# A GELU recurrence of 1024 steps: no stops between its segments, experts in slots of 14 steps, the next LayerNorm inside the last 30 steps, fillers of 320 columns

## The chip, the cores and the metric

The kernel runs on one core of a Trainium2 chip. The metric is the device time of one execution in microseconds (us). The core's engines are TensorE (PE, with its weight loads shown apart as PEld), VectorE (DVE), ScalarE (ACT), GpSimd (POOL) and SyncE (SP, which here issues transfers). Each engine runs its own queue of instructions in order; they meet by semaphores.

## The reference, cut to what matters

The input x has 2 sequences of 1024 tokens of 128 numbers. Two layers run one after the other, each a mixer and a mixture of experts with a LayerNorm ahead and a residual around. The part that the change touches is the second layer's mixer, a recurrence over time, together with the first layer's 16 routed experts, which the kernel computes beside it:

```python
def step(h, bu_t):                      # 1024 steps, one after the other
    h_new = gelu(h @ A.T + bu_t)
    return h_new, h_new @ C.T
# bu = layernorm(x) @ B.T ; out = layernorm(ys) * gamma + beta ; x = x + out
# x itself needs the first layer's experts:
# x = x + sum over experts of weight * (silu(x @ gate) * (x @ up)) @ down
```

So the inputs of step t need the experts' sum for token t, and each step needs the one before it.

## The kernel before, in words

Four parts run one after the other, with a barrier of all engines between them: the first mixer, the grouped experts (whose last part computes the experts for the first 256 tokens of each sequence only), the recurrence `gelu_recurrence`, and the second layer's attention and experts.

`gelu_recurrence` cuts the 1024 steps into four segments of 256 (`SEG`). While a segment's steps run, the experts for the tokens of the next segment are computed in between: one product, one gate or one addition per step, in slots of 16 steps per expert (`SLOT`; the offsets GATE, TANH, UP, GATED, HIDDEN, DOWN, ADD say in which steps of a slot each kind of operation stands). In the last segment the finished segments get their second LayerNorm (`finished_step`) in the same way.

One step on the engines, for both sequences at once (tiles of 128 x 2): the state is held as two fp16 parts, h1 (early) and h2 (the rest). TensorE adds A times h1 in two parts (L857, L858) to the sum of the step, runs a filler of 256 columns (`spare`, L816, a product whose result nobody reads), adds A times hq to the *guess* of the step (L863), and last adds A times h2 (L866). ScalarE makes three GELUs: the early one from the guess into h1 (L765), one of the full sum into hall (L769) and the same as fp16 into hq (L771). VectorE makes h2 = hall - h1 (L1001). The guess for step t uses hq of step t-1, so that h1 is there before the full sum is. After L866 TensorE does an expert's product (L832 gate and up, L838 down) or two more fillers.

The input part B times the normalised x is put into the sums' banks ahead of the steps, for 32 steps at a time (`inputs`, L809): four products of 32 columns, two of them in each of two steps in a row, at steps 14, 15, 46 and 47 of every 64. An fp32 product stands in the trace as two instructions.

At the end of a segment the recurrence stops: VectorE takes the mean and variance of the next segment's four tiles (L906, then fifteen small operations in a chain, then L910), TensorE transposes them (L844), ScalarE copies them (L756), TensorE makes the first four input products, and the steps go on. GpSimd copies the next segment's tiles of x (and the experts' weights for its tokens) into xc and cc, on which the experts' additions work, and adds beta (L787 to L799).

Of the kernel before, what the change touches and what calls it, by code (L numbers as in the profile page):

```python
# [7 lines left out]
F16 = mybir.dt.float16  # L8
# [6 lines left out]
P = 128  # L15
# [622 lines left out]
def gelu_recurrence(nc, own, a, m, ps):  # L638
# [18 lines left out]
    SLOT = RING // WR  # L657
    ROUNDS = SEG // RING
    GATE, TANH, UP, GATED, HIDDEN, DOWN, ADD = 0, 2, 4, 3, 7, 10, 12
# [3 lines left out]
    gb = sb("c_gb", [P, 2, D])  # L663
    h1 = sb("c_h1", [P, RING, B], F16)
    h2 = sb("c_h2", [P, RING, B], F16)
    hall = sb("c_hall", [P, B, T])
    xc = sb("c_xc", [P, 4, D])
    cc = sb("c_cc", [P, 4, E0])
    hq = sb("c_hq", [P, RING, B], F16)
    nx = sb("c_nx", [P, 4, D])  # L670
    nxT = sb("c_nxT", [P, B, SEG + RING])
# [8 lines left out]
    dve, nx_done, nxT_ps, nxT_done, xc_in = (sem("c_" + n) for n in ("dve", "nx", "nxT_ps", "nxT", "xc"))  # L680
    zero, split, h1_done, hf_done, h2_done, z_ps = (sem("c_" + n) for n in
                                                         ("zero", "split", "h1", "hf", "h2", "z"))
# [5 lines left out]
    cv = comb[:].rearrange("p (b c q) e -> p c b q e", b=B, q=SEG // P)  # L688
    pairs = lambda t: t[:].rearrange("p (b q) d -> p b q d", b=B)
# [8 lines left out]
    GUESSED = tuple(range(SEGS))  # L698
    EARLY = [SEG * c + s for c in GUESSED for s in range(SEG)]

# [9 lines left out]
    GUESS = 64  # L710

    def chunks(engine, begin, turn, end):

        for c in range(SEGS - 1):
            begin(c)
            for r in range(ROUNDS):
                turn(c, r, "experts")
            end(c)
        begin(SEGS - 1)
        for r in range(ROUNDS - 1):  # L720
            turn(SEGS - 1, r, "finished")
        turn(SEGS - 1, ROUNDS - 1, None)

    with nc.Block() as block:
# [25 lines left out]
        def _(act):  # L750
            nc.scalar.preload_act_table(ACT.Gelu)

            def begin(c):

                act.wait_ge(nxT_ps, c + 1)
                nc.scalar.copy(nxT[:, :, 0:SEG], ps[0][:].rearrange("p (b t) -> p b t", b=B)).then_inc(nxT_done, 1)  # L756

            def turn(c, r, beside):
                steps = c * SEG + r * RING
                tiles = c * (4 * E0) + r * (4 * WR)  # L760
                for s in range(RING):
                    t = steps + s
                    if t in EARLY:
                        act.wait_ge(guess_ps, EARLY.index(t) + 1)
                        nc.scalar.activation(h1[:, s, :], guess(s), ACT.Gelu, scale=1.0 / ZSCALE).then_inc(h1_done, 1)  # L765
# [965 lines left out]
```

## Time and profile before

| | us |
|---|---|
| median of 3 runs | 1476.27 (1475.41 to 1478.3) |
| the profiled execution, its own time | 1472.48 |
| its span | 1470.7 |
| the part of `gelu_recurrence`, barrier to barrier | 206.2 to 931.9 |
| first early GELU (L765) of the four segments | 218.4, 396.2, 573.9, 756.9 |
| the last early GELU | 923.6 |
| stretches of it in which TensorE's granted clock is 0.50 | 206.4 to 226.8, 390.7 to 404.3, 568.2 to 598.8, 749.1 to 759.3 |

How to read it: a time such as 860.91 is counted from the start of the span. The granted clock is the share of 2.4 GHz that TensorE got; 1.00 and 0.50 are its two levels here. In the timeline a row has start, duration, engine, line, operation, and what is written from what; in brackets how long the engine had been idle and which instruction's signal ended that. Durations of TensorE's rows hold their way through the array, so that starts, not ends, tell its pace.

### The profile page before, as it was taken

The numbers are of one execution on the slowest core, as the hardware profiler recorded it, in microseconds if no ns is written. First come the engines' busy times: TensorE is split into PE (matmuls) and PEld (weight loads), VectorE is DVE, ScalarE is ACT, GpSimd is POOL, SyncE is SP. The second block draws the span as 40 slices with busy tenths as digits, with TensorE's granted clock in tenths as the row PEclk, the third lists the DMA queues.
The fourth block names the chain that finished last, engine by engine and source line by source line (L and its number), as shares of the span: only waits on it lengthen the run. The fifth ranks groups of instructions, "written<-read, shape, count | busy, mean of one in ns | idle before, by whom it ended". The sixth has DMA issues, their size and how long they took to land. (4 is left out here: it accounts for less than half of the span.)

```text
span 1470.7 us, 32969 instructions
## 1 busy us (share of the span) xinstructions
PE 1330.5 (90%) x12368; PEld 871.8 (59%) x12388; DVE 871.3 (59%) x2773; ACT 788.2 (54%) x3896; POOL 86.1 (6%) x144
## 2 busy tenths in 40 slices
PE   5789879999899998999989999798888888889999
PEld 3565448888688887888866666323333333225776
DVE  5886864545455454454544442798898888832333
ACT  2101115665456663566645555378787878874333
POOL 0450000000000000000000000400000000000000
PEclk9999989999899997899989999899999999987999
DMA  2001120001000000000000000000000000000001
GB/s 51 1 1 33 33 63 18 23 18 50 12 23 18 23 18 18 18 18 23 7 2 2 2 2 2 15 1 1 2 2 1 2 1 1 2 1 1 22 14 37
DMA packets 19130, 21.38 MB, mean 15 GB/s; under 512 B 3800, under 2 KB 17696, under 8 KB 18976
## 3 DMA queue, kind: packets, MB, share of 16 engines
q1 hardware_dynamic: 18144, 18.56, 4.4%
q8 instruction: 94, 1.54, 0.4%
q10 hardware_dynamic: 832, 0.79, 0.2%
q14 instruction: 60, 0.49, 0.1%
HBM read 18.29 MB, written 1.05 MB: 13 GB/s over the span
## 5 line engine op out<-in xcount | busy, mean ns | idle before, releaser
L816 PE MATMUL banks<-c_A 128*128 128x256 f16 x1920 | 429.8, 274 | 0.0
L1001 DVE TENSOR_TENSOR c_h<-c_hall,c_h 128x2 f16<-128x2 f32 x1024 | 164.1, 160 | 377.9 <-ACT c_hall L769 377.9
L765 ACT ACTIVATE c_h<-banks 128x2 f16<-128x2 f32 x1024 | 176.4, 172 | 294.0 <-PE banks L863 294.0
L1474 DVE TENSOR_REDUCE d_mx<-banks 128x2 f32<-128x1024 f32 x256 | 302.0, 1219 | 39.7 <-PE banks L1361 34.3
L1227 ACT ACTIVATE d_ex<-banks 128x512 f32<-128x512 f32 x512 | 265.2, 605 | 58.8 <-PE banks L1386 58.8
L832 PE MATMUL banks<-xT,wt 128*128 128x128 f32 x768 | 189.2, 330 | 0.0
L863 PE MATMUL banks<-c_hq,c_A 128*128 128x2 f16 x1023 | 180.5, 176 | 0.0
L866 PE MATMUL banks<-c_h,c_A 128*128 128x2 f16 x1024 | 180.3, 176 | 0.0
L1386 PE MATMUL banks<-d_qm,d_rows 32*128 32x512 bf16 x512 | 134.3, 389 | 48.8 <-ACT d_ex L1227 40.7
L857 PE MATMUL banks<-c_h,c_A 128*128 128x2 f16 x1024 | 178.0, 174 | 0.0
L769 ACT ACTIVATE c_hall<-banks 128x2 f32<-128x2 f32 x1024 | 177.0, 173 | 0.0
L771 ACT ACTIVATE c_hq<-banks 128x2 f16<-128x2 f32 x1023 | 172.5, 169 | 0.0
L858 PE MATMUL banks<-c_h,c_A 128*128 128x2 f16 x1024 | 167.4, 163 | 0.0
L816 PEld LDWEIGHTS banks<-c_A 128*128 128x128 f16 x1920 | 154.1, 96 | 0.0
L857 PEld LDWEIGHTS banks<-c_h,c_A 128*128 128x128 f16 x1024 | 105.5, 103 | 68.4 <-ACT c_h L765 64.3
L1400 PE MATMUL banks<-d_ex,d_vs 128*32 128x256 f32 x2048 | 142.7, 398 | 0.0
L832 PEld LDWEIGHTS banks<-xT,wt 128*128 128x128 f32 x768 | 125.5, 205 | 0.0
L866 PEld LDWEIGHTS banks<-c_h,c_A 128*128 128x128 f16 x1024 | 100.7, 98 | 38.5
L863 PEld LDWEIGHTS banks<-c_hq,c_A 128*128 128x128 f16 x1023 | 97.8, 96 | 34.8
L858 PEld LDWEIGHTS banks<-c_h,c_A 128*128 128x128 f16 x1024 | 103.2, 101 | 2.5
L1386 PEld LDWEIGHTS banks<-d_qm,d_rows 32*128 32x128 bf16 x512 | 35.2, 91 | 113.5 <-ACT d_ex L1227 93.9
L1361 PE MATMUL banks<-d_rows 32*128 32x512 bf16 x512 | 89.6, 383 | 4.6 <-DVE d_mx L1474 3.7
(249 smaller groups left out, 1685.8 us busy)
## 6 DMA issues: line engine op xcount, KB each, us to landing
wt<-in_moe SPq DMA_DIRECT2D x64, 192.0 KB, 2.4
e_wt<-in_moe SPq DMA_DIRECT2D x8, 256.0 KB, 2.6
x<-in_x SPq DMA_DIRECT2D x4, 256.0 KB, 4.4
out_dram<-x SPq DMA_DIRECT2D x4, 256.0 KB, 2.3
d_sel<-in_sel SPq DMA_DIRECT2D x1, 768.0 KB, 5.9
wo_rep<-in_WoT ACTq DMA_DIRECT2D x8, 64.0 KB, 4.9
b_wsh<-in_moe SPq DMA_DIRECT2D x2, 192.0 KB, 3.1
ident<-in_ident ACTq DMA_DIRECT2D x1, 64.0 KB, 2.7
```

What stands on the lines that cost most here:

```text
L765: nc.scalar.activation(h1[:, s, :], guess(s), ACT.Gelu, scale=1.0 / ZSCALE).then_inc(h1_done, 1)
L769: nc.scalar.activation(hall[:, :, t], full(s), ACT.Gelu, scale=1.0 / ZSCALE).then_inc(hf_done, 1)
L771: nc.scalar.activation(hq[:, s, :], full(s), ACT.Gelu, scale=1.0 / ZSCALE).then_inc(hq_done, 1)
L816: nc.tensor.matmul(ps[6 - 2 * (s // HALF)][:, 2 * P:4 * P], A12[:, 0, :], A12[:].rearrange("p k d -> p (k d)"), start=False, stop=True, sk ...
L832: nc.tensor.matmul(ps[2 * up + i // 2][:, P * (i % 2):P * (i % 2) + P], wt[:, j, int(up), :], xT[:, bass.ds(t, P)], start=True, stop=True) ...
L857: nc.tensor.matmul(z, A12[:, 1, :], h1[:, prev, :], start=False, stop=True, skip_group_check=True)
L858: nc.tensor.matmul(z, A12[:, 0, :], h1[:, prev, :], start=False, stop=True, skip_group_check=True)
L863: nc.tensor.matmul(guess(s), A12[:, 0, :], (hq if t - 1 in EARLY else h1)[:, prev, :], start=False, stop=True, skip_group_check=True).then ...
L866: nc.tensor.matmul(z, A12[:, 0, :], h2[:, prev, :], start=False, stop=True, skip_group_check=True).then_inc(z_ps, 1)
L1227: nc.scalar.activation(ex[:, op % NE, :], slot(EXPS[op])[:], ACT.Exp, scale=0.5).then_inc(slot_out, 1)
L1386: nc.tensor.matmul(slot(use)[:], rows[r:r + 32, 1, n, at:at + P], qm[r:r + 32, g % 2, :], start=True, stop=True, tile_position=(r, 0)).the ...
L1474: nc.vector.tensor_reduce(mx[:, g % 2, kh, tile, 2 * heads:2 * heads + 2], banks[:, pair(use):pair(use) + 2, :], AX, ALU.max).then_inc(pai ...
```

## The change

- The four segments' steps become one loop of 1024 without a stop. The LayerNorm of the next segment's tiles is taken apart and put into steps 225 to 251 of the segment, one operation per step (`norm_step`); four transposes stand in steps 244 to 247, their copies, now by VectorE, in steps 247 to 250.
- The input products come one per step, each with a filler of 128 columns, and only in steps that hold no expert's product (`FEED`); the first four of a segment stand in steps 252 to 255 of the segment before.
- An expert's slot has 14 steps in place of 16, and its additions begin at its step 11 in place of 12 (the last one so falls on step 0 of the next slot). They work on x and comb in place of the copies xc and cc. GpSimd has nothing to do any more: VectorE adds beta, at step 2 of four slots of each segment.
- The filler ahead of the guess product has 320 columns in place of 256. The fillers after L866 stay two of 256 in steps without other work (one in steps with a transpose, and none beside the finished segments' products).
- At the start, 16 products of 128 x 512 that nobody reads stand ahead of the first transposes, and two behind them.

```diff
-    SLOT = RING // WR
-    GATE, TANH, UP, GATED, HIDDEN, DOWN, ADD = 0, 2, 4, 3, 7, 10, 12
+    SLOT = 14
+    GATE, TANH, UP, GATED, HIDDEN, DOWN, ADD = 0, 2, 4, 3, 7, 10, 11
+    LN_STATS = SLOT * E0 + ADD + 4 - SLOT
+    LN_NORM = LN_STATS + 4 + MOMENTS
+    LN_TURN, LN_COPY, LN_INPUT = LN_NORM + 1, LN_NORM + 4, SEG - 4
+    def place(q, at):
+        u, i = (q - at) // SLOT, (q - at) % SLOT
+        return (u, i) if 0 <= u < E0 and i < 4 else None
+    BETA_AT = [SLOT * u + 2 for u in range(1, 5)]
+    def busy(q):
+        return any(place(q, at) for at in (GATE, UP, DOWN))
+    FEED = {}
+    for c in range(SEGS):
+        for h in range(SEG // HALF):
+            own_steps = range(HALF * h + 2, HALF * h + HALF)
+            if h == SEG // HALF - 1:
+                free = range(LN_INPUT, SEG) if c + 1 < SEGS else ()
+            else:
+                free = [q for q in own_steps if (q % HALF >= 8 if c == SEGS - 1 else not busy(q))][:4]
+            for n, q in enumerate(free):
+                FEED[SEG * c + q] = (h + 1, n)
-    GUESS = 64
+    GUESS, FILL = 64, 320
...
# TensorE
-            pe.wait_ge(zero, 2)
-            pe.wait_ge(split, 1)
+            def feed(half, n):
+                par, early = n // 2, n % 2
+                bank = 4 + 2 * (half % 2) + (par + early) % 2
+                if half % (SEG // HALF) == 0 and n == 0:
+                    pe.wait_ge(nxT_done, 4 * (half // (SEG // HALF)) + 4)
+                nc.tensor.matmul(ps[bank][:, GUESS * early:GUESS * early + HALF], wABC[:, 1, :], ...)
+            def spare(s, n):
+                nc.tensor.matmul(ps[6 - 2 * (s // HALF)][:, P:P + n], A12[:, 0, :], fill[:, 0:n], ...)
+            def idle_product():
+                nc.tensor.matmul(ps[7][:], ident[:], xT[:, 0:CH], start=True, stop=True)
+            for _ in range(16):
+                idle_product()
+            for i in range(4):
+                pe.wait_ge(nx_done, i + 1)
+                nc.tensor.transpose(ps[0][:, P * i:P * i + P], nx[:, i, :], ident[:]).then_inc(nxT_ps, 1)
+            for _ in range(2):
+                idle_product()
+            pe.wait_ge(split, 2)
+            for n in range(4):
+                feed(0, n)
+            for t in range(T):
...
+                spare(s, FILL)
...
+                if t in FEED:
+                    half, n = FEED[t]
+                    feed(c * (SEG // HALF) + half, n)
+                    spare(s, P)
+                elif c < SEGS - 1:
+                    expert_product(c, q)
+                    if not busy(q):
+                        spare(s, 2 * P)
+                        if not LN_TURN <= q < LN_TURN + 4:
+                            spare(s, 2 * P)
+                    if LN_TURN <= q < LN_TURN + 4:
+                        i = q - LN_TURN
+                        pe.wait_ge(nx_done, 4 * c + 4 + i + 1)
+                        nc.tensor.transpose(ps[i][:, 0:P], nx[:, i, :], ident[:]).then_inc(nxT_ps, 1)
...
# VectorE
+            for t in range(T):
+                c, q, s = t // SEG, t % SEG, t % RING
+                ve.wait_ge(hf_done, t + 1)
+                nc.vector.tensor_tensor(h2[:, s, :], hall[:, :, t], h1[:, s, :], ALU.subtract).then_inc(h2_done, 1)
+                if c < SEGS - 1:
+                    expert_step(c, q)
+                    norm_step(c, q)
+                    beta_step(c, q)
...
-            def end(c):
-                ve.wait_ge(added, c * (4 * E0) + (4 * E0 + 4))
-                norm(c + 1, Chain(ve, dve, c * NORM + LINKS), [xc[:, i, :] for i in range(4)])
```

## Rows read from the trace of the kernel before

**Rows 1.** The page: its first line, the span.

```profile
span 1470.7 us, 32969 instructions
```

**Rows 2.** Instructions of line 765: duration min/median/max, first and last start, shapes.

```profile
L765 ACT ACTIVATE c_h<-banks x1024: 167/172/174, 218.4 to 923.6; 128x2 f16<-128x2 f32 x171
```

**Rows 3.** Timeline of one quiet step (start, us, engine, line, operation, [idle <-releaser]).

```profile
860.91 0.18 PE L866 MATMUL banks<-c_h,c_A 128*128 128x2 f16 x1
861.13 0.17 ACT L769 ACTIVATE c_hall<-banks 128x2 f32<-128x2 f32 x1
861.20 0.17 ACT L771 ACTIVATE c_hq<-banks 128x2 f16<-128x2 f32 x1
861.28 0.27 PE L816 MATMUL banks<-c_A 128*128 128x256 f16 x1
861.34 0.16 DVE L1001 TENSOR_TENSOR c_h<-c_hall,c_h 128x2 f16<-128x2 f32 x1 [0.22 <-ACT c_hall L769]
861.42 0.18 PE L863 MATMUL banks<-c_hq,c_A 128*128 128x2 f16 x1
861.55 0.18 PE L866 MATMUL banks<-c_h,c_A 128*128 128x2 f16 x1
```

**Rows 4.** Timeline, ScalarE, an early GELU 41 steps before the last.

```profile
897.45 0.17 ACT L765 ACTIVATE c_h<-banks 128x2 f16<-128x2 f32 x1 [0.27 <-PE banks L863]
```

**Rows 5.** Timeline, ScalarE, the early GELUs round the first stop.

```profile
386.48 0.17 ACT L765 ACTIVATE c_h<-banks 128x2 f16<-128x2 f32 x1 [0.27 <-PE banks L863]
...
396.19 0.17 ACT L765 ACTIVATE c_h<-banks 128x2 f16<-128x2 f32 x1 [2.28 <-PE banks L863]
```

**Rows 6.** Timeline, TensorE, two feed steps and a step beside an expert's product.

```profile
250.45 0.18 PE L866 MATMUL banks<-c_h,c_A 128*128 128x2 f16 x1
250.49 0.38 PE L816 MATMUL banks<-c_A 128*128 128x256 f16 x2
250.71 0.53 PE L809 MATMUL banks<-c_nxT,c_w 128*128 128x32 f32 x4
251.07 0.17 PE L857 MATMUL banks<-c_h,c_A 128*128 128x2 f16 x1
...
251.26 0.16 PE L866 MATMUL banks<-c_h,c_A 128*128 128x2 f16 x1
...
252.06 0.16 PE L866 MATMUL banks<-c_h,c_A 128*128 128x2 f16 x1
...
252.72 0.18 PE L866 MATMUL banks<-c_h,c_A 128*128 128x2 f16 x1
...
253.07 0.18 PE L857 MATMUL banks<-c_h,c_A 128*128 128x2 f16 x1
```

**Rows 7.** Windows: stretch, its length, busy by engine, granted clock, DMA.

```profile
109.30:121.40 12.10, 12.07 (x28) 5.38 (x29) 10.38 (x52) 0.00 (x0) 0.00 (x0) 1.00 0.34 100
206.40:226.80 20.40, 11.70 (x82) 9.74 (x82) 9.84 (x48) 5.08 (x34) 2.26 (x4) 0.50 0.18 56
568.20:598.80 30.60, 28.35 (x209) 23.77 (x210) 10.41 (x56) 9.80 (x86) 0.79 (x2) 0.50 0.03 8
```

**Rows 8.** Timeline: dense products of the stage before; start of this stage, ScalarE.

```profile
109.33 12.26 PE L458 MATMUL banks<-xT,ident 128*128 128x512 f32 x28 [1.63 <-PEq L192]
...
206.18 1.28 ACT L751 ACT_TABLE_LOAD   x1 [3.79 <-PEq L421]
...
218.42 0.17 ACT L765 ACTIVATE c_h<-banks 128x2 f16<-128x2 f32 x1 [2.28 <-PE banks L863]
...
219.35 0.17 ACT L765 ACTIVATE c_h<-banks 128x2 f16<-128x2 f32 x1 [0.63 <-PE banks L863]
```

**Rows 9.** Timeline, VectorE, the normalisation of four tiles at the first stop.

```profile
391.64 1.11 DVE L910 TENSOR_SCALAR c_nx<-c_xc,c_small 128x128 f32<-128x128 f32 x4
```

**Rows 10.** Timeline, ScalarE, early GELUs of two steps behind the feed steps.

```profile
252.24 0.17 ACT L765 ACTIVATE c_h<-banks 128x2 f16<-128x2 f32 x1 [0.50 <-PE banks L863]
...
252.84 0.17 ACT L765 ACTIVATE c_h<-banks 128x2 f16<-128x2 f32 x1 [0.31 <-PE banks L863]
```

More of the change, by code:

```diff
@@ L751, in _ @@
             nc.scalar.preload_act_table(ACT.Gelu)
[L753 to L765, printed above, removed]
-                    act.wait_ge(z_ps, t + 1)
-                    if t not in EARLY:
-                        nc.scalar.activation(h1[:, s, :], full(s), ACT.Gelu, scale=1.0 / ZSCALE).then_inc(h1_done, 1)
-                    nc.scalar.activation(hall[:, :, t], full(s), ACT.Gelu, scale=1.0 / ZSCALE).then_inc(hf_done, 1)
-                    if t in EARLY and t + 1 in EARLY:
-                        nc.scalar.activation(hq[:, s, :], full(s), ACT.Gelu, scale=1.0 / ZSCALE).then_inc(hq_done, 1)
-                    if beside == "experts" and s % SLOT in (TANH, TANH + 2):
-                        q = (s % SLOT - TANH) // 2
-                        act.wait_ge(gate_ps, tiles + (4 * (s // SLOT) + 2 * q + 2))
-                        nc.scalar.activation(th[:, 2 * q:2 * q + 2, :].rearrange("p i c -> p (i c)"), ps[q][:, 0:2 * P],
-                                             ACT.Tanh, scale=0.5).then_inc(th_done, 2)
@@ L779, in _ @@
[L779 to L799 removed]
+            act.wait_ge(nxT_ps, 4)
@@ new lines, in _ @@
+            nc.scalar.copy(nxT[:, :, 0:SEG], ps[0][:].rearrange("p (b t) -> p b t", b=B)).then_inc(nxT_done, 4)
+            for t in range(T):
+                c, q, s = t // SEG, t % SEG, t % RING
+                act.wait_ge(guess_ps, t + 1)
+                nc.scalar.activation(h1[:, s, :], guess(s), ACT.Gelu, scale=1.0 / ZSCALE).then_inc(h1_done, 1)
+                act.wait_ge(z_ps, t + 1)
+                nc.scalar.activation(hall[:, :, t], full(s), ACT.Gelu, scale=1.0 / ZSCALE).then_inc(hf_done, 1)
+                if t + 1 < T:
+                    nc.scalar.activation(hq[:, s, :], full(s), ACT.Gelu, scale=1.0 / ZSCALE).then_inc(hq_done, 1)
+                gate = place(q, TANH) if c < SEGS - 1 else None
+                if gate and gate[1] in (0, 2):
+                    u, k = gate[0], gate[1] // 2
+                    act.wait_ge(gate_ps, 4 * (E0 * c + u) + 2 * k + 2)
+                    nc.scalar.activation(th[:, 2 * k:2 * k + 2, :].rearrange("p i c -> p (i c)"), ps[k][:, 0:2 * P],
+                                         ACT.Tanh, scale=0.5).then_inc(th_done, 2)
@@ L886, in _ @@
-            chunks(nc.tensor, begin, turn, lambda c: None)
+            def feed(half, n):
[3 more added lines that the diff above has]
+                    pe.wait_ge(nxT_done, 4 * (half // (SEG // HALF)) + 4)
+                nc.tensor.matmul(ps[bank][:, GUESS * early:GUESS * early + HALF], wABC[:, 1, :],
+                                 nxT[:].rearrange("p b t -> p t b")[:, bass.ds(HALF * (half % (SEG // HALF)) + par, HALF // 2, step=2), :],
+                                 start=(par == 0), stop=True, skip_group_check=True)
```

258 lines of the change are left out of this document (107 added, 151 removed).

## The prediction

> **What bounds the kernel now.** I read the profile in this order: the span, where the recurrence lies in it, one quiet step, and then each place where a step is longer than a quiet one. The span is 1470.7 us [rows 1], and the run that was profiled took 1472.48, 3.8 us less than the median of the runs shown (1476.27). The recurrence is the stretch between the first and the last of the 1024 early GELUs of line 765: 218.4 to 923.6, 705.2 us [rows 2], nearly half the span. The change touches this stretch and the 12 us before it, and nothing else.
>
> A quiet step is a closed ring, and the reader is to see that no engine in it is short of time [rows 3]. The last product of the state (L866) starts at 860.91, the GELU that reads it (L769) at 861.13, the subtraction of it on VectorE (L1001) at 861.34, and the next L866 at 861.55: three hops of 0.21, 0.64 together. The precise pace follows from a quiet stretch at the end: early GELU 982 (counted from 0) is at 897.45 [rows 4] and the last at 923.6, 41 intervals in 26.15 us, 0.638 each. 1023 intervals at that pace would be 652.7 us. The recurrence holds 705.2 - 652.7 = 52.5 us more. Three things make them up.
>
> The three stops between segments: the early GELU goes from 386.48 to 396.19 without a step between [rows 5], 9.71 where 0.64 is due. Three stops of that length lose 27.2 us.
>
> The feed steps: where two input products are issued in one step, TensorE becomes the bound. The L866 of three steps in a row are at 250.45, 251.26, 252.06 and 252.72, 2.27 us for what is 1.91 at the quiet pace [rows 6]: 0.36 lost at each pair of feed steps. There are 8 pairs in a segment, 7 in the last, 31 in all: 11.2 us.
>
> The clock: it stands at 0.50 (the lower level, 1.2 GHz) for 20.4 us round the start and again after each stop, 30.6 us the longest time [rows 7]; elsewhere in the stretch it is at 1.00. 14.1 us are left for it, and the size fits: a step at the lower level takes 219.35 - 218.42 = 0.93 [rows 8], 0.29 more; the first low stretch holds 226.8 - 218.4 = 8.4 us of steps, 9 of them, the third (first early GELU at 573.9) 24.9 us or 27: 36 steps, 10 us, and the other two, shorter, the rest.
>
> **The change part by part.** *No stops.* The LayerNorm of the next segment moves into steps 225 to 251, one operation per step, and its four input products into steps 252 to 255. 27.2 us go, if these operations fit beside the ring. VectorE: the subtraction (L1001, 0.16) is due every 0.638, and an operation of 128 columns is 0.28 (L910, four in 1.11 [rows 9]), so 0.2 us of each step stay empty; a step has one such operation, as now. TensorE is where a new wait stands in front of the ring: in steps 244 to 247 the transpose waits for the normalised tile that VectorE makes one step earlier, and the next step's two products (L857, L858) are queued behind it. VectorE starts the tile some 0.5 to 0.6 after L866 (0.43 to L1001 and a part or all of its 0.16 [rows 3]), and it takes 0.28: 0.78 to 0.88, that is 0.14 to 0.24 into the next step. A transpose is one instruction where an expert's product of the same size is two in 0.35 [rows 6], so I take 0.16. L857 starts 0.30 to 0.40 into the step. Beside an expert's product it starts at 0.35 already (252.72 to 253.07 [rows 6]) without harm. Price: nothing to 0.02 per step, 12 steps: 0 to 0.3 us.
>
> *Feeds one at a time.* A new feed step holds one input product and a filler of 128 columns in place of two fillers of 256 or an expert's product, and the feed steps are those in which no expert's product falls. From rows 6: four instructions of input products cost 251.07 - 250.71 = 0.36, two cost 0.18 to 0.22, a filler of 128 columns 0.06 (two of 256 in 250.71 - 250.49 = 0.22), so L857 would come some 0.33 after L866, before the 0.35 of an expert's step. All 11.2 us go.
>
> *No low clock inside.* The stops that precede the low stretches are gone; TensorE has work in every step of the 1024. 14 us go.
>
> *Experts in 14 steps, additions from step 11.* The same 12 x 16 x 3 products, gates and additions in fewer steps. The addition in step 11 now waits for a product issued in the same step 11: TensorE issues it right after L866 and frees itself 0.35 later, VectorE comes to it at 0.5. Even a wait of 0.1 would end before the next subtraction at 1.07. Nothing. The next expert's first product needs two additions that are by then two steps old. GpSimd's copies and additions go to VectorE's empty step 2 (0.28). Weights are requested at the same events, three experts (27 us) ahead. Nothing.
>
> *Fillers of 320 columns.* 64 columns more, 0.43 ns each (two fillers of 256 in 0.22 [rows 6]): 0.027 in every step. In a quiet step the filler starts at 861.28 and the guess product L863, which waits for the third GELU (861.20 + 0.17), at 861.42 [rows 3]: 0.14 for a filler that keeps TensorE 0.137. It just fits. But there is a second ring: guess product, early GELU, L857, filler, next guess product. Behind the feed steps it runs at its own pace, 252.24 to 252.84, 0.60 to 0.61 [rows 10]; with 0.027 more it is 0.633 against 0.638. That holds, with 5 ns to spare. A step in which it is pushed back (the expert's first product, the transposes) won't catch up quickly, but a late guess meets the main ring only where it costs more than some 0.06. I price it at 0 to 5 ns a step, 0 to 5 us, and take 1 us for this and the transposes together.
>
> *Start.* Sixteen dense products of 512 columns now stand before the first transpose. Instructions of the same kind ran at the start of the stage before, 28 of them, the first start to the last end in 12.26 us [rows 8], the last reaching 0.2 over the pace: 0.43 each. Sixteen products are 32 of them: 13.7 us. From 206.2, where the other engines begin [rows 8], they end at 219.9. Then four transposes (0.16 each, 0.6), two more products (1.7, the copy to SBUF beside them), four input products (0.2 each, 0.8) and 0.4 to the first early GELU (filler 0.14, hop 0.21, small products): 223.4 against 218.42, +5.0. Here the change costs something. The clock has two ends: in the kernel before it is low from 206.4 [rows 7], 0.2 us after the new products begin. At the lower level throughout they would take 13.7 us more; the row nearest in kind, L458 after a stop of 1.63 us [rows 8], ran at the upper level throughout [rows 7]. I allow two of sixteen at the lower level: +1.7, so +6.7, and keep 0 and 13.7 for the range.
>
> The page "TensorE: Matmul & The Clock Gate" of the Trainium skill (Part 1) says that "the default state is throttled, and activity releases the throttle". By it the dense products would hold or soon regain the upper level and the sum would be some 1.7 us lower; the trace agrees only in part, since after the second stop TensorE was busy 28.35 of 30.60 us at the lower level [rows 7].
>
> **Sum.** Recurrence -52.5 + 1, start +6.7: -44.8 us. Against the profiled run that is 1427.7, against the median 1431.5. The low stretches differ in length from stop to stop (10 to 31 us), so part of the 3.8 us between the two may go with them: I take 1430.
>
> **The rivals.** *The second ring takes over.* If the filler of 320, with the signals round it, costs 10 to 20 ns more than its columns, every step takes 0.643 to 0.653: +5 to +15, 1435 to 1445. For it speaks the margin of 5 ns; against it, that quiet steps leave the filler its time.
>
> *The clock falls inside the recurrence.* Ten times four feed steps stand in a row (seven in the last segment, one at the end of each other), and these hold the least work for TensorE. If the clock fell at half of them for 10 us each, 11 steps x 0.29 (with the longer filler 0.34) x 5 = 19 us: 1449. Against: no row shows it fall while steps run, only when TensorE stands. The same mechanism is the one that ends on the other side: in place of -45 it needs 45 / 0.34 = 132 steps at the lower level, an eighth of all. If it fell at all ten places and stayed low for the 24.9 us of steps seen after the second stop, that is 249 us or 260 steps, +88: 1518.
>
> *The stops stay in another form.* If a transpose or the first feed of a segment waited for VectorE's chain (a wait placed too early), the ring would stand there. The chain now has one step of 0.638 per link where it takes 0.2, so I see no link that is late; at 3 us a boundary it would be 1439.
>
> *A cold start.* All sixteen products at the lower level: 1442.
>
> **How the numbers follow.** Forecast as summed, 1424 to 1435: 0.66. Second ring: 0.12. Clock falling, not often: 0.08; often enough to be slower than before: 0.03. A stop left: 0.04. Cold start: 0.05. Better than 1424: 0.02. The range runs from 1424 to 1446: it leaves out the clock's cases and little else. A measurement of this kernel can tell 0.2% (3 us) from no change. Faster by more than that: 0.95; within it: 0.02; slower: 0.03. The predicted time is 1430.
>
> **What would show it.** The early GELU from first to last in 653 to 655 us where it is now 705.2, no gap over 1 us in it, L866 every 0.638 in feed steps too; the clock at 1.00 from the first step to the last; the first early GELU at 223 to 225. It is wrong if L863 starts later than 0.05 after the third GELU's end and takes L866 with it (second ring), if the clock is 0.50 anywhere between the first step and the last, or if L857 waits for a transpose.

## The result, and the profile after

The kernel before took 1476.90 us (median of 4 runs, 1475.41 to 1478.30), the changed kernel 1421.34 us (1421.72, 1433.12, 1420.95, 1419.64). The ratio is 0.9641, with a 95% interval of 0.9588 to 0.9694: faster. In a second sitting the unaltered changed kernel took 1429.05 us (1431.67, 1434.37, 1424.39, 1426.43) beside 1478.46, ratio 0.9663 [0.9627, 0.9698]. The forecast of 1430 is a ratio of 0.9687 against 1476.27, inside both intervals; its range of 1424 to 1446 began 2.7 us above the median of the first sitting.

The profiled run of the changed kernel took 1421.72 us. Its page begins as follows; the second line is the granted TensorE clock in tenths, 40 slices of the span:

```profile
span 1419.9 us, 32662 instructions
...
PEclk9899999999999999999999999999999999998999
```

In the changed kernel's numbering the early GELU of line 765 is L767, the fourth product of the step (L866) is L845, the guess product (L863) L842, the pair L857, L858 is L837, L838, the filler (L816) L794, an input product (L809) L788, the subtraction (L1001) L1003; the operation that makes a normalised tile (L910) is L948, and the transposes of these tiles are L860; the new dense products are L819. An expert's products are now L809 and L814. The second and third GELU of a step are still L769 and L771. The first row is that of all early GELUs (min/median/max in ns, first and last start), as [rows 2]:

```profile
L767 ACT ACTIVATE c_h<-banks x1024: 172/172/173, 225.5 to 878.5; 128x2 f16<-128x2 f32 x171
```

And this is the recurrence as one window of each kernel, before and then after (stretch, length, busy time of PE, PEld, DVE, ACT, POOL, then the granted clock, the DMA share and GB/s):

```profile
218.40:923.60 705.20, 687.48 (x7471) 539.74 (x7471) 329.30 (x1845) 394.00 (x3168) 5.78 (x10) 0.96 0.05 16
```

```profile
225.50:878.50 653.00, 653.00 (x7286) 515.27 (x7286) 334.65 (x1873) 377.63 (x3166) 0.00 (x0) 1.00 0.06 17
```

The 1024 steps now take 653.0 us, 0.638 each, at a clock of 1.00 throughout, with no gap for TensorE. The span divides so (us; "barrier" is where ScalarE loads its table, 206.18 in [rows 8]):

| part | before | after | difference | forecast |
|---|---|---|---|---|
| start of the span to the barrier | 206.18 | 208.27 | +2.1 | 0 |
| barrier to the first early GELU | 12.24 | 17.21 | +5.0 | +6.7, of which 5.0 at the upper clock |
| first to last early GELU | 705.20 | 653.01 | -52.2 | -51.5 |
| last early GELU to the end | 547.05 | 541.45 | -5.6 | 0 |

The first and the last part run the same code in both kernels, and yet they moved by 3.5 us together. That became the main question. What the parts hold of the lower clock goes the same way: 13.7 us before and 20.5 after ahead of the barrier, 38.9 and 25.0 behind the last early GELU, none of it after the change between the first and the last early GELU, where it was 63.0 before.

First the steps themselves. Feed steps on TensorE: two steps that hold an input product each, then one beside an expert's product, up to the start of the next (start, us, engine, line, operation):

```profile
230.43 0.18 PE L845 MATMUL banks<-c_h,c_A 128*128 128x2 f16 x1
230.47 0.39 PE L788 MATMUL banks<-c_nxT,c_w 128*128 128x32 f32 x2
...
230.77 0.18 PE L837 MATMUL banks<-c_h,c_A 128*128 128x2 f16 x1
...
231.07 0.18 PE L845 MATMUL banks<-c_h,c_A 128*128 128x2 f16 x1
...
231.71 0.18 PE L845 MATMUL banks<-c_h,c_A 128*128 128x2 f16 x1
231.75 0.47 PE L814 MATMUL banks<-wt,c_hid 128*128 128x128 f32 x2
232.05 0.17 PE L837 MATMUL banks<-c_h,c_A 128*128 128x2 f16 x1
...
232.35 0.18 PE L845 MATMUL banks<-c_h,c_A 128*128 128x2 f16 x1
```

L845 starts every 0.64, where [rows 6] had 0.81 and 0.80. L837 comes 0.34 after L845 beside an input product, and 0.34 beside an expert's. At the end of a segment, with the transposes, and on VectorE (DVE) the tile that the first of them reads:

```profile
380.93 0.34 DVE L948 TENSOR_SCALAR c_nx<-x,c_small 128x128 f32<-128x128 f32 x1
...
381.07 0.18 PE L845 MATMUL banks<-c_h,c_A 128*128 128x2 f16 x1
381.11 0.27 PE L794 MATMUL banks<-c_fill,c_A 128*128 128x256 f16 x1
...
381.32 0.33 PE L860 MATMUL banks<-ident,c_nx 128*128 128x128 f32 x1
...
381.49 0.17 PE L837 MATMUL banks<-c_h,c_A 128*128 128x2 f16 x1
...
381.71 0.18 PE L845 MATMUL banks<-c_h,c_A 128*128 128x2 f16 x1
...
382.37 0.18 PE L845 MATMUL banks<-c_h,c_A 128*128 128x2 f16 x1
...
383.01 0.18 PE L845 MATMUL banks<-c_h,c_A 128*128 128x2 f16 x1
...
383.68 0.18 PE L845 MATMUL banks<-c_h,c_A 128*128 128x2 f16 x1
```

The transpose waits a little for its tile: the filler ahead of it keeps TensorE until 381.22 by its columns, the tile is done at 381.27, the transpose starts at 381.32. L837 follows 0.42 after L845, a little behind the 0.30 to 0.40 that the prediction gave. Two of the four intervals are 0.66 to 0.67 in place of 0.638: some 0.06 us a boundary, 0.2 for the three boundaries. The rest of a step, late in the stretch, as [rows 3]:

```profile
860.81 0.17 ACT L771 ACTIVATE c_hq<-banks 128x2 f16<-128x2 f32 x1
...
860.90 0.30 PE L794 MATMUL banks<-c_fill,c_A 128*128 128x320 f16 x1
...
861.04 0.17 PE L842 MATMUL banks<-c_hq,c_A 128*128 128x2 f16 x1
```

The filler begins 0.14 ahead of the guess product and takes 0.137 at the pace of the prediction, so it ends just as the guess product starts. That is 0.06 after the third GELU's end (860.98), where [rows 3] had 0.05: it just fits, as forecast.

### The profile page after: what moved, and what is told of

The parts are those of the page before. It is cut to its first block and busy times, and to the rows that moved or that the text cites. A ratio compares the mean times of both kernels' runs of the same rounds, so it can differ in the third digit from the quotient of the medians.

```text
span 1419.9 us, 32662 instructions
## 1 busy us (share of the span) xinstructions
PE 1308.1 (92%) x12220; PEld 856.3 (60%) x12240; DVE 875.4 (62%) x2801; ACT 772.1 (54%) x3893; POOL 78.1 (6%) x130
## 5 line engine op out<-in xcount | busy, mean ns | idle before, releaser
L794 PE MATMUL banks<-c_fill,c_A 128*128 128x320 f16 (+1 forms) x1760 | 421.4, 282 | 0.0
L1003 DVE TENSOR_TENSOR c_h<-c_hall,c_h 128x2 f16<-128x2 f32 x1024 | 164.5, 161 | 327.9 <-ACT c_hall L769 327.9
L767 ACT ACTIVATE c_h<-banks 128x2 f16<-128x2 f32 x1024 | 176.5, 172 | 277.5 <-PE banks L842 273.2
L845 PE MATMUL banks<-c_h,c_A 128*128 128x2 f16 x1024 | 181.6, 177 | 0.0
L809 PE MATMUL banks<-xT,wt 128*128 128x128 f32 x768 | 179.1, 315 | 0.0
L837 PE MATMUL banks<-c_h,c_A 128*128 128x2 f16 x1024 | 178.3, 174 | 0.0
L769 ACT ACTIVATE c_hall<-banks 128x2 f32<-128x2 f32 x1024 | 177.5, 173 | 0.0
L842 PE MATMUL banks<-c_hq,c_A 128*128 128x2 f16 x1023 | 171.0, 167 | 0.0
L771 ACT ACTIVATE c_hq<-banks 128x2 f16<-128x2 f32 x1023 | 170.9, 167 | 0.0
L838 PE MATMUL banks<-c_h,c_A 128*128 128x2 f16 x1024 | 167.2, 163 | 0.0
L794 PEld LDWEIGHTS banks<-c_fill,c_A 128*128 128x128 f16 x1760 | 158.7, 102 | 0.0
L837 PEld LDWEIGHTS banks<-c_h,c_A 128*128 128x128 f16 x1024 | 97.8, 96 | 66.8 <-ACT c_h L767 51.1
L1399 PE MATMUL banks<-d_ex,d_vs 128*32 128x256 f32 x2048 | 137.8, 387 | 0.2 <-ACT d_ex L1226 0.2
L845 PEld LDWEIGHTS banks<-c_h,c_A 128*128 128x128 f16 x1024 | 97.7, 95 | 39.9
L809 PEld LDWEIGHTS banks<-xT,wt 128*128 128x128 f32 x768 | 119.2, 195 | 0.0
L842 PEld LDWEIGHTS banks<-c_hq,c_A 128*128 128x128 f16 x1023 | 97.5, 95 | 29.3
L838 PEld LDWEIGHTS banks<-c_h,c_A 128*128 128x128 f16 x1024 | 100.6, 98 | 0.0
```

What stands on the lines that cost most here:

```text
L769: nc.scalar.activation(hall[:, :, t], full(s), ACT.Gelu, scale=1.0 / ZSCALE).then_inc(hf_done, 1)
L771: nc.scalar.activation(hq[:, s, :], full(s), ACT.Gelu, scale=1.0 / ZSCALE).then_inc(hq_done, 1)
L794: nc.tensor.matmul(ps[6 - 2 * (s // HALF)][:, P:P + n], A12[:, 0, :], fill[:, 0:n], start=False, stop=True, skip_group_check=True)
L809: nc.tensor.matmul(ps[2 * bool(up) + i // 2][:, P * (i % 2):P * (i % 2) + P], wt[:, u % WR, int(bool(up)), :], xT[:, t:t + P], start=True, ...
L837: nc.tensor.matmul(z, A12[:, 1, :], h1[:, prev, :], start=False, stop=True, skip_group_check=True)
L838: nc.tensor.matmul(z, A12[:, 0, :], h1[:, prev, :], start=False, stop=True, skip_group_check=True)
```

## The experiments

My theory: a step is set by the ring of three hops, anything else in it is hidden up to a margin that the filler nearly uses up; the stops, the feeds in pairs and the low clock behind the stops are what the kernel before paid, and the parts around the recurrence have nothing to do with the change. The rivals: that the longer filler itself carries the gain (or costs some), that the dense products hold the clock at the start, and that the stops or the feeds cost nothing by themselves. Each run was measured beside the kernel before on the same chip: at 1464.60 us for the first four kernels, 1476.61 for the next four, 1478.46 for the last four. What fillers and dense products write is read by nothing.

**The size of the filler.** 256 columns and 384 columns in place of 320:

```diff
-    GUESS, FILL = 64, 320
+    GUESS, FILL = 64, 256
```

> The changed kernel with the filler ahead of the guess product at 256 columns, as before the change. Theory (two rings: the main one of 0.638 us sets the pace, the guess ring is 0.634 with 320 columns and 0.607 with 256): the 1024 steps take 653 us from first to last early GELU, as with 320; only the guess product starts 0.027 earlier in steps where TensorE is late. The transposes' steps (0.74 and 0.66 in the changed kernel) come out up to 0.03 shorter. Rival (the longer filler is what keeps the clock up): the granted clock falls to 0.50 somewhere between first and last step, and each such step costs 0.29. Second question, for all runs: the part behind the last early GELU has the same code everywhere. It took 547.0 us before the change and 541.4 after. If that gap is chance in the clock of that part, the runs here scatter over about 540 to 548, along with the time at the lower clock in it; if the change brought it, all kernels with the change stay at 541 to 542.

> The changed kernel with a filler of 384 columns. Theory (two rings): the guess ring becomes 0.634 + 0.027 = 0.661 and takes over from the main one of 0.638: 0.023 more in each of the 1023 intervals, 653 becomes 676 us, and the whole time rises by 23 to 24. Rival (TensorE has slack for any filler of this size, the pace comes from the main ring alone): 653, no change. Second rival (the guess ring adds to the main one rather than replacing it): 653 + 1023 x 0.055 = 709.

With 256 the recurrence took 652.91 us, no different from 653.0, at a clock of 1.00 in the profiled run:

```profile
223.80:876.80 653.00, 653.00 (x7287) 520.02 (x7287) 335.00 (x1873) 400.63 (x3166) 0.00 (x0) 1.00 0.06 17
```

The longer filler neither gives nor costs anything here while the steps run. With 384 it took 674.66, 21.65 more. The second ring sets the pace then, as a step and the early GELUs of the kernel with 384 columns show:

```profile
399.88 0.18 ACT L771 ACTIVATE c_hq<-banks 128x2 f16<-128x2 f32 x1
...
400.05 0.32 PE L794 MATMUL banks<-c_fill,c_A 128*128 128x384 f16 x1
...
400.21 0.16 PE L842 MATMUL banks<-c_hq,c_A 128*128 128x2 f16 x1
...
400.42 0.17 ACT L767 ACTIVATE c_h<-banks 128x2 f16<-128x2 f32 x1 [0.36 <-PE banks L842]
...
401.08 0.17 ACT L767 ACTIVATE c_h<-banks 128x2 f16<-128x2 f32 x1 [0.36 <-PE banks L842]
```

The third GELU ends at 400.06, and the guess product comes 0.15 later, where the filler ends by its columns (400.05 + 0.165). The steps are 0.66 each. That is the 0.633 of the prediction plus 64 columns of 0.43 ns (0.661), so the second ring exists, it is priced rightly, and at 320 columns it is by this sum 5 ns short of taking over. The whole stretch came out 1 us below the 676 expected, and far from the 709 of the rings adding up. Times: 1442.14 us (1433.86, 1450.43), ratio 0.984 [0.9763, 0.9916], and 1441.52 (1444.30, 1438.73), 0.9835 [0.979, 0.9881]. The kernel with 256 columns did not keep the changed kernel's time although its recurrence is as fast: its tail (the part from the last early GELU to the end) took 555.33 in the profiled run, outside the 540 to 548 that I had expected of chance, and by their mean clocks its other run had some 55 us more at the lower level, at places that no trace shows.

**The dense products at the start.** Seven before the transposes and one behind them in place of sixteen and two; and none at all:

```diff
-            for _ in range(16):
+            for _ in range(7):
...
-            for _ in range(2):
+            for _ in range(1):
```

> The changed kernel with 7 dense products in place of 16 ahead of the first transposes, and 1 in place of 2 behind them. Theory (the 16 products alone set the start: the normalised tiles are ready 6.2 us after the barrier, the split weights 7.8 us, and 7 products end after 6.0): the first early GELU comes 9.0 us after the barrier's first instruction on ScalarE in place of 17.2, the clock stays at 1.00, and the kernel is 8 us faster than the changed one. Rival (9 products less are too few to hold the clock over the wait for the split weights): the first 10 to 25 us of steps run at 0.93 to 0.96 a step, 3 to 8 us are given back, and the gain is 0 to 5 us.

> The changed kernel without any dense product at the start. Theory (dense products buy the clock): the first early GELU comes some 9.5 to 10.5 us after the barrier in place of 17.2, but the granted clock is 0.50 for 10 to 30 us of the first steps, each 0.29 to 0.34 longer: 3 to 9 us given back, 0 to 4 us faster than the changed kernel, and slower than with 7 products. Rival (the steps bring the clock up by themselves at once, the longer filler helping): low for under 5 us of steps, 6 us faster than the changed kernel.

In the changed kernel the start looks so on TensorE:

```profile
208.30 13.97 PE L819 MATMUL banks<-xT,ident 128*128 128x512 f32 x32 [1.59 <-PEq L421]
...
222.55 1.88 PE L819 MATMUL banks<-xT,ident 128*128 128x512 f32 x4
224.27 0.98 PE L788 MATMUL banks<-c_nxT,c_w 128*128 128x32 f32 x8
```

and with seven products:

```profile
207.23 6.25 PE L819 MATMUL banks<-xT,ident 128*128 128x512 f32 x14 [1.59 <-PEq L421]
...
214.96 1.08 PE L788 MATMUL banks<-c_nxT,c_w 128*128 128x32 f32 x8 [0.18 <-DVE c_A L900]
```

Seven give a start of 9.07 us in place of 17.21, as worked out, and the clock stays at 1.00 through a recurrence of 653.21:

```profile
216.30:869.50 653.20, 653.20 (x7286) 515.30 (x7286) 335.00 (x1873) 378.31 (x3166) 0.00 (x0) 1.00 0.06 17
```

So eight of the 17 us bought nothing in this run. Without any the start is 10.04 us, and then the kernel without dense products is at the lower clock for 71.7 us, the recurrence 22.4 us longer at 675.45:

```profile
207.30:279.00 71.70, 67.33 (x484) 55.13 (x485) 28.81 (x151) 23.15 (x209) 0.00 (x0) 0.50 0.09 25
279.00:890.60 611.60, 611.60 (x6821) 479.43 (x6821) 311.26 (x1750) 352.52 (x2958) 0.00 (x0) 1.00 0.06 16
```

I had expected 3 to 9 us of it: my price came from the 20.4 us of the kernel before [rows 7]. The mechanism held, the size did not. Times: 1422.45 us (1427.63, 1426.84, 1417.89, 1418.06), ratio 0.9695 [0.9651, 0.9738], and 1446.81 (1445.87, 1447.75), 0.9871 [0.9831, 0.9912]. The 8 us that I had expected of seven products in the whole time don't show against the 1421.34 of the changed kernel, in another sitting; in the profiled run the tail hides them, 556.34 against 541.45. The two last kernels below give the cleaner comparison.

**The stops put back.** LayerNorm, transposes, copies and input products of the next segment all behind the last step of a segment, everything else as changed; and the same with 36 fillers while VectorE works:

```diff
-                if t in FEED:
+                if t in FEED and q < LN_INPUT:
...
+                    if q == SEG - 1:
+                        for i in range(4):
+                            pe.wait_ge(nx_done, 4 * c + 4 + i + 1)
+                            nc.tensor.transpose(ps[i][:, 0:P], nx[:, i, :], ident[:]).then_inc(nxT_ps, 1)
+                        for n in range(4):
+                            feed((c + 1) * (SEG // HALF), n)
...
-                    norm_step(c, q)
+                    if q == SEG - 1:
+                        for k in range(LN_STATS, LN_COPY + 4):
+                            norm_step(c, k)
```

```diff
                     if q == SEG - 1:
+                        for _ in range(36):
+                            spare(s, FILL)
                         for i in range(4):
```

> The changed kernel with the three stops put back: the LayerNorm of the next segment, its transposes, copies and first four input products all stand behind step 255 of the segment, one after the other; the rest stays. Theory (sum of the prediction): each stop costs 9.1 to 9.6 us of gap between two early GELUs, 27 to 29 in all, and the granted clock falls to 0.50 after each, for 2 to 25 us of steps (0.29 to 0.34 more each, 1 to 8 us): the stretch from first to last early GELU goes from 653 to 685 to 705 us. Rival (the denser steps bring the clock up at once, the clock was no part of the gain): 680 to 682, and the clock is low only inside the gaps.

> The same as stops_back, with 36 fillers of 320 columns (0.14 us each, 5 us) on TensorE while VectorE does the LayerNorm chain. Theory (a stop costs its chain and, apart from that, the clock): the gaps stay at 9 to 9.6 us or get shorter by what the transposes and input products gain at the upper level (1 to 1.5 us), the clock stays at 1.00, and the stretch is 653 + 3 x (7.5 to 9.1) = 676 to 681 us. The difference to stops_back is the price of the clock. Rival (the clock falls all the same, TensorE being idle for the copies): as stops_back.

With idle stops: 1539.45 us (1533.06, 1545.85), ratio 1.0422 [1.0318, 1.0525], slower than the kernel before. The recurrence took 767.02, 114 us more than in the changed kernel, where I had expected 685 to 705 in all. The first stop and the step behind it, then the three stretches at the lower clock:

```profile
386.85 0.17 ACT L767 ACTIVATE c_h<-banks 128x2 f16<-128x2 f32 x1 [0.27 <-PE banks L842]
...
395.53 0.17 ACT L767 ACTIVATE c_h<-banks 128x2 f16<-128x2 f32 x1 [8.31 <-PE banks L842]
...
396.51 0.17 ACT L767 ACTIVATE c_h<-banks 128x2 f16<-128x2 f32 x1 [0.69 <-PE banks L842]
```

```profile
390.30:584.90 194.60, 192.90 (x1400) 158.41 (x1400) 73.49 (x376) 65.96 (x610) 0.00 (x0) 0.50 0.05 14
625.80:697.50 71.70, 68.57 (x492) 56.13 (x493) 28.43 (x147) 22.87 (x211) 0.00 (x0) 0.50 0.04 12
820.40:834.10 13.70, 11.30 (x79) 8.43 (x80) 5.54 (x30) 2.71 (x27) 0.00 (x0) 0.50 0.00 1
```

The stops themselves cost 3 x (8.68 - 0.638) = 24.1 us, near the 27.2 of the three in the kernel before. The other 90 are about 270 steps at 0.97 where 0.638 is due. With TensorE kept busy through the stops the recurrence took 673.73, a little under the 676 to 681 expected: three gaps of 7.65 (21.0 us), the clock at 1.00, nothing else:

```profile
227.80:901.50 673.70, 672.31 (x7412) 526.14 (x7412) 338.28 (x1873) 377.81 (x3166) 0.00 (x0) 1.00 0.06 16
```

So the stop and the clock behind it are two separate prices, 21 to 24 us and, by the difference of the two kernels, 767.02 - 673.73 - 3 x (8.68 - 7.65) = 90 us. Time 1444.12 us (1448.48, 1439.76), 0.9776 [0.9705, 0.9847].

**The inputs in pairs.** Two input products in a step again, behind two fillers of 256, in half as many steps:

```diff
-                    feed(c * (SEG // HALF) + half, n)
-                    spare(s, P)
+                    spare(s, 2 * P)
+                    spare(s, 2 * P)
+                    if n < 2:
+                        feed(c * (SEG // HALF) + half, 2 * n)
+                        feed(c * (SEG // HALF) + half, 2 * n + 1)
```

> The changed kernel with the input products put back into pairs: of the four feed steps the first two hold two input products each behind two fillers of 256 columns, the other two hold the two fillers alone. Theory (0.36 us lost at each pair of such steps, now with a filler 0.027 longer): 31 pairs, 0.36 to 0.45 each: the stretch goes from 653 to 664 to 667 us. Rival (what cost the time before was that such a step also stood beside an expert's product): under 3 us, 653 to 656.

The recurrence took 665.98, as expected: 13.0 us more, or 0.42 for each of 31 pairs of such steps. Its steps on TensorE:

```profile
246.43 0.18 PE L845 MATMUL banks<-c_h,c_A 128*128 128x2 f16 x1
246.47 0.38 PE L794 MATMUL banks<-c_fill,c_A 128*128 128x256 f16 x2
246.68 0.53 PE L788 MATMUL banks<-c_nxT,c_w 128*128 128x32 f32 x4
247.05 0.17 PE L837 MATMUL banks<-c_h,c_A 128*128 128x2 f16 x1
...
247.27 0.16 PE L845 MATMUL banks<-c_h,c_A 128*128 128x2 f16 x1
...
248.09 0.16 PE L845 MATMUL banks<-c_h,c_A 128*128 128x2 f16 x1
```

L837 waits behind the two products until 0.62 after L845, and the steps take 0.84 and 0.82. The prediction's 11.2 us came from the same sum with the filler of 256. Time 1444.57 us (1450.18, 1438.95), 0.9779 [0.9688, 0.987].

**No fillers at all** in the steps:

```diff
         def spare(s, n):
+            return
```

> The changed kernel without any filler in the steps (the dense products at the start stay). Theory (fillers hold the clock, nothing else): the granted clock falls to 0.50 inside the steps and stays there for most of them; a step is then bound by the ring with slower products or by TensorE, 0.70 to 0.78 us, and the stretch from first to last early GELU takes 700 to 790 us in place of 653. Rival (the products of the steps alone are enough): 650 to 655.

1487.69 us (8 runs, 1474.50 to 1489.95), ratio 1.0061 [1.0021, 1.0101]. The recurrence is one long stretch at the lower clock:

```profile
225.40:932.40 707.00, 665.41 (x5529) 573.98 (x5528) 335.42 (x1873) 361.06 (x3165) 0.00 (x0) 0.50 0.05 15
```

Without the fillers the clock falls 2.3 us behind the first early GELU, with no stop ahead of it, and stays down to the end of the stretch; with them it fell in no profiled run while steps ran. The steps take 0.69 in place of 0.638. All that the change gains in the recurrence (-52.2) is lost again by +54.0 if they are left out.

**The part behind the recurrence.** Up to here the part from the last early GELU to the end, the same code in all, had taken between 540 and 559 us. Two runs of unaltered code, one of each kernel, and then two changed kernels with fillers of 512 columns in the last stretch of the attention (25 of them in the trace, not 18 as the expectation says), of which the second also has seven dense products at the start:

```diff
+                if t >= ALL_UNITS + 2:
+                    if t == ALL_UNITS + 2:
+                        pe.wait_ge(pair_out, MAXIMA[ALL_UNITS - 1] + 1)
+                    nc.tensor.matmul(ps[pair(0) + 1][:], idb[:], part[:, 0, 0:CH], start=True, stop=True)
```

> The changed kernel once more, unaltered. Theory (what the forecast missed is chance in the clock of the part behind the last early GELU, whose code is the same in all kernels): the stretch up to the last early GELU repeats within 0.5 us (17.2 us of start, 653.0 us of steps), while the part behind it comes out anywhere from 540 to 556 us, with the time at 0.50 in it from 20 to 60 us; the whole times scatter over 1418 to 1436. Rival (the change shortened that part): it repeats at 541 to 542.

> The kernel before the change once more. Theory (chance in the clock): the part behind the last early GELU is not 547.0 again but again somewhere in 540 to 556, and the low stretches behind the start and the three stops have other lengths than 8.4, 8.1, 24.9 and 2.4 us of steps, so the 705.2 us from first to last early GELU change by some us too (700 to 712). Rival (both are properties of the kernel): 547 and 705 within 1 us.

> The changed kernel with one filler product of 512 columns per unit in the last 18 units of the second layer's attention, where the products for the maxima have ended and TensorE is emptier; nothing else. Theory (the scatter comes from the clock there: the way from the last maximum to the output projection was 31.7 us without low clock in it and 43.8 with 27 us of it): the clock stays at 1.00 there, this way takes 31.5 to 33 us in every run, the part behind the last early GELU 540 to 545, and the whole times lie within 1416 to 1424. Rival (that way is set by something else and the clock only goes along with it): it still takes up to 44 us, or the fillers stand in the way and it takes over 34 at 1.00.

> The changed kernel with 7 and 1 dense products at the start in place of 16 and 2, and with the fillers of tail_fill. Theory: both gains add up: 8.1 us less than tail_fill, 1408 to 1416 us, and 5 to 20 us less than the changed kernel. Rival (7 products keep the clock up only in some runs): like tail_fill in some runs, with steps at 0.95 after the start.

The tail of the changed kernel, run again, took 554.76 where the first profiled run had 541.45, with 59.0 us at the lower clock in it; its start took 17.21 and its recurrence 653.15, as the first time. So the change didn't shorten the tail. In the kernel before, run again (one run, 1472.21 us), the tail took 548.93 and the recurrence 702.04: its low stretches had other lengths, so the gain of 52.2 in the recurrence holds some 3 us of chance too.

The scatter sits mostly in one stretch, from the last of the attention's maxima to its output projection. The windows of it in the profiled runs of before, before again, after, after again, the kernel with 384 columns, and the one with fillers in the tail:

```profile
1297.03:1336.44 39.41, 31.68 (x263) 11.96 (x261) 2.36 (x6) 24.50 (x48) 1.22 (x5) 0.74 0.00 1
```

```profile
1297.78:1334.54 36.76, 29.33 (x263) 11.40 (x260) 2.36 (x6) 24.50 (x48) 1.22 (x5) 0.81 0.00 1
```

```profile
1251.01:1284.08 33.07, 25.60 (x263) 10.89 (x261) 2.36 (x6) 24.51 (x48) 1.22 (x5) 0.95 0.00 1
```

```profile
1250.19:1294.02 43.83, 36.16 (x263) 12.37 (x260) 2.36 (x6) 24.51 (x48) 1.22 (x5) 0.61 0.00 1
```

```profile
1274.97:1306.64 31.67, 24.20 (x262) 10.41 (x260) 2.36 (x6) 24.50 (x48) 1.22 (x5) 1.00 0.00 1
```

```profile
1254.29:1289.73 35.44, 32.92 (x288) 12.70 (x285) 2.36 (x6) 24.51 (x48) 1.23 (x5) 1.00 0.00 1
```

In the first five the instructions are the same, and VectorE's and ScalarE's busy times as well; TensorE is without work for 7.4 to 7.7 us in all five, so what differs is how long its own instructions take. Length follows clock: 31.67 at 1.00, 33.07 at 0.95, 36.76 at 0.81, 39.41 at 0.74, 43.83 at 0.61. The time at the lower clock in the longest is 2 x (1 - 0.61) x 43.83 = 34 us, which costs 43.83 - 31.67 = 12.2: 0.36 us for each us at the lower clock. Between the first profiled runs of before and after, this stretch is 6.3 us shorter (39.41 to 33.07), more than the whole 5.6 of the table. With fillers the clock holds at 1.00, but they take 3.8 us themselves (35.44 against 31.67): my expectation of 31.5 to 33 missed, and what I had named as a rival, over 34 at 1.00, came.

Those two kernels took 1425.83 us (1427.43, 1421.66, 1427.71, 1424.22), ratio 0.9637 [0.9612, 0.9661], and 1417.19 (1416.94, 1414.07, 1419.57, 1417.44), 0.9586 [0.9563, 0.9609]. The unaltered changed kernel had 1429.05 in the same sitting, 3 us more at the median, but the intervals of the two ratios overlap: that the fillers in the tail gain anything is not shown. The four runs differ by 6 us in place of 10. The last kernel is 8.6 us below the one with fillers in the tail alone, where the shorter start is worth 8.1 by the traces (9.08 against 17.21). So the start's gain is shown in whole times too. Both kernels came out above what I had expected, 1416 to 1424 and 1408 to 1416.

The same slope stands in whole runs. Each run has a mean granted clock, and 2 x (1 - clock) x span is its time at the lower level. The eight runs of the changed kernel go from 1419.64 us (clock 0.986, 40 us low) to 1434.37 (0.975, 72 us low); 23 runs of the kernel before beside the experiments go from 1462.30 (0.964, 105 us low) to 1480.95 (0.951, 145 us low). A straight line through either has a slope of 0.37 us per us at the lower clock, with correlations of 0.94 and 0.98. So nearly all of the scatter goes along with the clock; that the clock makes the time, and not the reverse, is shown for the attention's stretch and for the steps of the recurrence, not for every part. What makes it fall in one execution and not in the next, no run shows.

## Why the prediction came out as it did

*What bounds the kernel* was right. The ring's pace of 0.638 from a quiet stretch holds for all 1024 steps: 652.7 forecast, 653.0 measured. The three things on top of it are now shown one by one, by putting each back: stops of 21 to 24 us (27.2 forecast for the ones of before), pairs of inputs 13.0 (11.2), and a clock price behind stops in which TensorE stands (90), gone when fillers run in the stops.

*No stops.* Right, mechanism and size. The transpose waits for its tile, as the prediction has it, and L837 behind it comes at 0.42 where 0.30 to 0.40 was given; it costs 0.2 us over three boundaries (0 to 0.3 forecast). Two small readings were off: 0.28 is the pace of four such operations in a row [rows 9], while one alone takes 0.34, and the 0.05 from the tile's end to the transpose's start was left out.

*Feeds, experts, additions, fillers.* Right. The allowance of 1 us for the second ring and the transposes together turned out 0.3 (653.0 over 652.7). A step pushed back by an expert's first product does come back slowly, some 6 ns a step in the trace (early GELUs 0.632 apart in place of 0.638), yet without touching the main ring. The first half of the prediction's sign for the second ring did come: at the median of all steps the guess product starts 0.08 after the third GELU's end. The second half did not: L845 keeps 0.638 at the median, and only 7 of 1023 intervals are over 0.65.

*The start.* +5.0 was the sum at the upper clock and +5.0 is what came. I had added 1.7 for two cold products, by a row of the kernel before in which the clock falls at 206.4. It didn't fall there, nor in any of the profiled runs with dense products at the start. This term was oversized by 1.7.

*The sum and the untouched parts* is the step that failed: "The change touches this stretch and the 12 us before it, and nothing else." The code is untouched, but its time is not constant. I took the 753 us ahead of the barrier and behind the last early GELU as constant, and kept half of the 3.8 us by which the profiled run stood under the median. From 1430 down to 1421.3 the account is: 1.7 cold products, 0.7 second ring, 2.3 of the offset (the half that I kept, and rounding), 3.5 in the code that the change doesn't touch (-5.6 behind, +2.1 ahead), 0.4 from the profiled run to the median: 8.6. Neither the offset nor the 3.5 us belongs to the change. In the profiled runs the time at the lower clock ahead of the barrier rose by 6.8 us, behind the recurrence it fell by 13.9; at 0.36 each, an estimate from the attention's stretch, that is +2.5 and -5.0 where +2.1 and -5.6 came. The profiled run of the kernel before at clock 0.957 (1472.48) and later runs of it at 0.952 (1477.78 to 1479.18) differ by the clock too. The trace of before already held the sign, a clock of 0.74 in the attention's last stretch, outside of the recurrence where I looked for it. A range that counts only what the change touches was too narrow at its lower end: eight runs of the changed kernel in two sittings have a median of 1425.4, inside the range, and spread over 15 us, two thirds of the 22 us that I gave. I had put the chance of less than 1424 at 0.02; three of the eight runs are below it. Which side of 1424 a sitting's median falls on is luck, and so is the second sitting's 1429.05, beside the forecast of 1430: the sum had 2.4 us too much in its own terms, and that sitting's profiled run had a tail 13.3 us longer than the first's against it.

*The rivals.* The second ring does not take over at 320 columns, and at 384 it does, at the price given. The clock never fell while steps ran with fillers, in all profiled runs that had neither a stop nor a cold start, so that rival was right to be kept small. Its mechanism is real: with fillers gone, or with idle stops, the kernel is slower than before, by 0.6% and 4.2%. In the kernel without fillers it fell while steps ran, which no row of before had shown. What I mis-sized in it was the stay, 10 to 31 us in the rows of before and up to 194.6 us here. The price per step (0.29 to 0.34) held: 0.335 (the steps at the lower clock behind the idle stops take 0.973 on average). No stop is left: no interval of the early GELUs is over 0.74 us.

Open remains how much each part of the change gives at the median of many runs, since each experiment's total is mixed with the clock of its tail; the parts are shown in the recurrence of profiled runs, not in totals. Open also is whether fillers of 256 columns hold the clock in every run.

## What to carry to other kernels

When the clock of an engine can fall, look for the lower level in the whole span before making a range, and let the scatter of the parts that stay as they are into it: here 0.37 us for each us at the lower clock, 15 us between runs of the same kernel. A stop of a busy engine has two prices, its length and what follows at the lower clock, and the second can be several times the first; filling the stop removes the second alone, moving its work into slack of other steps removes both. Work that only keeps an engine busy is worth having up to the point where it joins a ring that sets the pace, and that point can be read from the trace to a few ns.

## What the runs showed of the hardware

The lower clock can stay for long after a stop although TensorE is busy by the records: in the kernel with idle stops TensorE was busy 192.90 of the 194.60 us at 0.50 behind the first stop, and behind equal stops the lower clock stayed for 71.7 and 13.7 us. With the fillers of 256 columns of the kernel before the stretches behind its stops were 10 to 31 us (the table of the time before). Why they differ in length, the runs don't tell. The page "TensorE: Matmul & The Clock Gate" of the Trainium skill (Part 1) says that the default state is throttled and that activity releases the throttle. The trace agrees for the start (1.00 behind seven dense products, 0.50 for 71.7 us without them) and for the stops with fillers (1.00); behind the first idle stop 192.90 us busy by the records went by before the release. The same part calls the penalty of the ramp under 1% of a typical span. Here the one ramp of the kernel without dense products cost 22.4 of 1444.1 us, 1.6%, and the three behind idle stops 90 of 1531.3 us, 6%; the measurement decides.

Nor does busy time in the records tell the clock: without fillers it was at 0.50 through the recurrence, with TensorE busy 665.41 of 707.00 us.
